# Routing steps spread over two slots, the last batch kept in SBUF, and two tile tables instead of one

### Which function is being tuned?

```python
# x: [8, 512, 128]; sa, ca, ga, sb, cb, gb: modulation per batch, from c
h = layernorm(x) * (1 + ca) + sa
q, k, v = h @ Wq, h @ Wk, h @ Wv                 # 16 heads of 64
attn = softmax(q @ k.T / 4 + rel_bias[buckets])   # 512 x 512 per head
x = x + ga * ((attn @ v) @ Wo)
h = layernorm(x) * (1 + cb) + sb
scores = h @ Wg.T                                 # 8 experts, the best 2 are used
y = (silu(h @ W1[e].T) * (h @ W2[e].T)) @ W3[e].T # hidden width 352
x = x + gb * sum(score_e * y_e for the best two e)
```

### What was edited?

- In the attention part the routing of the batch before is laid out differently over slots 4 and 5. The transposition stands behind the first scores of slot 4, the gate scores behind the third. The best two experts are found in slot 5, in three pieces, and the one-hot is made by eight small operations instead of one with broadcasts.
- `x_out` lives on into the expert part, so the last batch is not loaded from `x1_dram` ahead of its routing. It is loaded later with the others.
- The tile table is made twice. The 49 tiles that the counts of seven batches fill in any case come first (`EARLY`), before the last batch is routed. The other 22 follow from a second table (`LATE`), made in the third pass of the DVE's tile loop.
- SP begins with the row loads after the first table. The eight pad stores and the waits for the last batch's rows stand ahead of tile 49.

```diff
+EARLY = -(-(2 * S * (B - 1) - NE * (P - 1)) // P)
+LATE = TILES - EARLY
...
-                    if b >= 1 and p == 4:
+                    if b >= 1 and p == 5:
                         choose(b - 1)
...
                     exponentials(b, p, 0)
+                    if p == 4 and b >= 1:
+                        modulate_routed(b - 1)
                     exponentials(b, p, 1)
...
-                def top_two(r):
+                def best_scores(r):
...
-                    step(ins)
+                    ins.then_inc(r_max, 1)
+
+                def best_experts(r):
+                    dve.wait_ge(r_max, r + 1)
                     for t in range(NT):
                         ins = nc.vector.max_index(best_at[:, t, :], best[:, t, :], score[:, t, :])
-                    step(ins)
+                    ins.then_inc(r_index, 1)
+
+                def one_hot(r):
+                    dve.wait_ge(r_index, r + 1)
                     step(nc.vector.tensor_copy(best_f[:, :, :], best_at[:, :, 0:2]))
                     dve.wait_ge(r_found, r)
-                    nc.vector.tensor_tensor(
-                        chosen[:, :, :, :], lead_sb[:, 0:NE].unsqueeze(1).unsqueeze(1).to_broadcast([P, NT, 2, NE]),
-                        best_f[:, :, :].unsqueeze(3).to_broadcast([P, NT, 2, NE]), ALU.is_equal).then_inc(r_best, 1)
+                    for t in range(NT):
+                        for k in range(2):
+                            ins = nc.vector.tensor_scalar(chosen[:, t, k, :], lead_sb[:, 0:NE], best_f[:, t, k:k + 1],
+                                                          None, ALU.is_equal)
+                    ins.then_inc(r_best, 1)
...
+                    if p == 5 and b >= 1:
+                        best_scores(b - 1)
                     near_bias(b, p, 0)
...
                     near_bias(b, p, 1)
+                    if p == 5 and b >= 1:
+                        best_experts(b - 1)
...
                     near_bias(b, p, 3)
-                    if p == 4 and b >= 1:
-                        top_two(b - 1)
...
                     if p == 4 and following:
                         normalise(b + 1)
+                    if p == 5 and b >= 1:
+                        one_hot(b - 1)
...
-                    if p == 4 and b >= 1:
-                        transpose_routed(b - 1)
...
                     scores_b(b, p, 1)
+                    if p == 4 and b >= 1:
+                        transpose_routed(b - 1)
                     if outputs:
                         weighted_values(b, p - 1, 0)
-                    if p == 4 and b >= 1:
-                        gate_scores(b - 1)
...
                     scores_b(b, p, 2)
+                    if p == 4 and b >= 1:
+                        gate_scores(b - 1)
...
                 for i in range(TILES):
+                    if i == EARLY:
+                        sp.wait_ge(table_ready, 2)
+                        for e in range(NE):
+                            first = sp.value_load(pad_i[0:1, e:e + 1], min_val=0, max_val=NE * REGION - P)
+                            sp.dma_start(rows_dram[bass.ds(first, P)], pads[e * P:(e + 1) * P]).then_inc(padded, 16)
+                        for j in range(2 * NT):
+                            sp.wait_ge(r_sent[j], 16 * B)
+                        sp.wait_ge(padded, 16 * (NE + 1))
                     first = sp.value_load(off_i[0:1, i:i + 1], min_val=0, max_val=NROWS - P)
...
-                dve.wait_ge(in_last, 16)
                 for t in range(NT):
-                    ins = nc.vector.tensor_scalar(xn[:, t, :], x1[:, B - 1, t, :], rstd[:, t:t + 1],
+                    ins = nc.vector.tensor_scalar(xn[:, t, :], x_out[:, t, :], rstd[:, t:t + 1],
...
+                early_tiles()
                 dve.wait_ge(gate_mm, 1)
...
                 low_rows(0)
                 for i in range(TILES + 1):
+                    if i == 3:
+                        late_tiles()
                     if i + 1 < TILES:
                         low_rows(i + 1)
...
                 pe.wait_ge(table_ready, 1)
                 pe.wait_ge(ext_copied, 2)
+                pe.wait_ge(slots_ready, 1)
                 pe.wait_ge(w_lo, NSLICE)
...
                 for i in range(TILES + 2):
+                    if i == EARLY:
+                        pe.wait_ge(table_ready, 2)
```

More of the change, by code:

```diff
@@ L129, in build @@
         ext = keep("ext", [P, NT, 2, ROW])
+        x_out = keep("x_out", [P, NT, D])
         taken = keep("taken", [P, 2, NT + 1, NE], BF16)
@@ L134, in build @@
                   x1_dram, line_dram, line_bf_dram, far_dram, gate_dram, rows_dram, modT, stats2, eye,
-                  wg_sb, tri_sb, ones, lead_sb, dest_sb, ext, taken, r_sent)
+                  wg_sb, tri_sb, ones, lead_sb, dest_sb, ext, x_out, taken, r_sent)
         experts(nc, ps, w1, w2, w3, route, pads, x1_dram, gate_dram, rows_dram, y_dram, modT, stats2, eye,
-                wg_sb, tri_sb, ones, lead_sb, dest_sb, ext, taken, r_sent, out)
+                wg_sb, tri_sb, ones, lead_sb, dest_sb, ext, x_out, taken, r_sent, out)
 def attention(nc, ps, x, wq, wk, wv, wo, rel_bias, cT, wmod, onehot, pick, ident, flip, wg, tri, route, dest,
               x1_dram, line_dram, line_bf_dram, far_dram, gate_dram, rows_dram, modT, stats2, eye,
-              wg_sb, tri_sb, ones, lead_sb, dest_sb, ext, taken, r_sent):
+              wg_sb, tri_sb, ones, lead_sb, dest_sb, ext, x_out, taken, r_sent):
     with ExitStack() as ctx:
@@ L181, in attention @@
         x_res = sb("x_res", [P, NT, D])
-        x_out = sb("x_out", [P, NT, D])
         mean_var = sb("mean_var", [P, B * NT, 2])
@@ L236, in attention @@
         r_chain = sem("r_chain"); r_norm = sem("r_norm"); r_refined = sem("r_refined"); r_xt = sem("r_xt"); r_mod = sem("r_mod")
-        r_gate = sem("r_gate"); r_score = sem("r_score"); r_best = sem("r_best"); r_taken = sem("r_taken")
+        r_gate = sem("r_gate"); r_score = sem("r_score"); r_best = sem("r_best"); r_max = sem("r_max"); r_index = sem("r_index"); r_taken = sem("r_taken")
         r_back = sem("r_back"); r_ext = sem("r_ext"); r_rank = sem("r_rank"); r_place = sem("r_place")
@@ L785, in slot @@
                         high_tokens(b + 1)
-                    if p == 4 and b >= 1:
-                        modulate_routed(b - 1)
                     if p == 5 and b >= 1:
@@ L1332, in experts @@
 def experts(nc, ps, w1, w2, w3, route, pads, x1_dram, gate_dram, rows_dram, y_dram, modT, stats2, eye,
-            wg_sb, tri_sb, ones, lead_sb, dest_sb, ext, taken, r_sent, out):
+            wg_sb, tri_sb, ones, lead_sb, dest_sb, ext, x_out, taken, r_sent, out):
     with ExitStack() as ctx:
@@ L1368, in experts @@
         total = sb("total", [P, NE])
-        count = sb("count", [1, NE])
+        base = sb("base", [1, 2])
+        count = sb("count", [1, 2, NE])
         over = sb("over", [1, NE, MAXT + 1])
-        tiles_of = sb("tiles_of", [1, NE])
+        full = sb("full", [1, NE])
+        done = sb("done", [1, NE + 1])
+        left = sb("left", [1, NE])
         before = sb("before", [1, NE, NE])
@@ L1374, in experts @@
         gap = sb("gap", [1, NE])
-        past = sb("past", [1, TILES, NE])
-        past_gap = sb("past_gap", [1, TILES, NE])
+        past = sb("past", [1, EARLY, NE])
+        past_gap = sb("past_gap", [1, EARLY, NE])
         exp_f = sb("exp_f", [1, TILES])
@@ L1398, in experts @@
         c_row = route_sb[0:1, 113 + TILES:113 + 2 * TILES]
-        in_x1 = sem("f_in_x1"); in_last = sem("f_in_last")
+        in_x1 = sem("f_in_x1")
         in_w12 = [sem(f"f_in_w12_{j}") for j in range(NSLICE)]
@@ L1432, in load_x1 @@
                     sp.dma_start(x1[:, b, :, :], x1_dram[b].rearrange("(t p) d -> p t d", p=P)
-                                 ).then_inc(in_last if b == B - 1 else in_x1, 16)
-                load_x1(B - 1)
+                                 ).then_inc(in_x1, 16)
                 sp.dma_start(route_sb[:, :], route).then_inc(in_consts, 16)
@@ L1445, in _ @@
                 sp.wait_ge(table_ready, 1)
[L1446 to L1451, removed]
-                for i in range(TILES):
+                for i in range(TILES):
+                    if i == EARLY:
[6 more added lines that the diff above has]
+                        sp.wait_ge(padded, 16 * (NE + 1))
                     first = sp.value_load(off_i[0:1, i:i + 1], min_val=0, max_val=NROWS - P)
@@ L1459, in _ @@
                     if i == RING:
-                        for b in range(B - 1):
+                        for b in range(B):
                             load_x1(b)
@@ L1563, in step, with tile_table @@
                     dve.wait_ge(chain, steps[0])
+                def tile_table(n, first):
+                    tiles = slice(first, first + n)
+                    step(nc.vector.tensor_tensor(
+                        before[:, :, :], c_before, left[:, :].unsqueeze(1).to_broadcast([1, NE, NE]), ALU.mult))
```

(58 more changed lines are left out.)

### What did one profiled run look like?

How to read it: one execution, slowest core, us unless ns; L and a number is a source line. 1 busy time by engine, 2 the same in 40 slices (tenths; PEclk the granted TensorE clock), 3 DMA queues, 4 the chain that set the end, 5 groups by cost and what they waited for, 6 DMA issues and landing times. The chain is left out here.

```text
span 1336.4 us, 19896 instructions
## 1 busy us (share of the span) xinstructions
PE 1206.5 (90%) x5619; PEld 708.9 (53%) x5619; DVE 954.7 (71%) x2466; ACT 663.0 (50%) x1081; POOL 748.3 (56%) x596
## 2 busy tenths in 40 slices
PE   4779999999999999999999999999999982599991
PEld 1354446444644464455445544654464432489991
DVE  5567885888588858876886788587858755356665
ACT  3536555555455546554556455555545542244440
POOL 1025663756576756675757666675657664334441
PEclk9689999999999999999999999999999996789996
DMA  7744452644364545554454444454536415422226
GB/s 202 229 101 103 103 129 65 150 108 109 81 148 97 115 93 122 115 131 93 113 115 113 113 109 99 107 127 97 120 84 149 99 28 187 121 60 64 65 62 199
DMA packets 112385, 151.23 MB, mean 113 GB/s; under 512 B 16668, under 2 KB 56492, under 8 KB 112200
## 3 DMA queue, kind: packets, MB, share of 16 engines
q1 hardware_dynamic: 107960, 141.04, 44.3%
q0 software_dynamic: 4320, 8.92, 2.0%
HBM read 35.12 MB, written 15.08 MB: 38 GB/s over the span
## 5 line engine op out<-in xcount | busy, mean ns | idle before, releaser
L583 POOL TENSOR_TENSOR half_sum<-probs 128x1024 f32<-128x1024 f32 x128 | 304.3, 2378 | 243.5 <-ACT probs L728 229.4
L886 DVE CUSTOM_DVE_ANT_0 ps<-ps,bias_qk 128x512 f32<-128x512 f32 x512 | 349.4, 705 | 69.5 <-PE ps L1126 59.9
L728 ACT ACTIVATE probs<-ps 128x1024 f32<-128x1024 f32 x256 | 256.6, 1022 | 83.5 <-DVE ps L897 79.3
L1200 PE MATMUL ps<-probs,v_sb 128*64 128x512 f32 x1024 | 279.6, 627 | 3.9 <-DVE o_sb L913 3.9
L897 DVE TENSOR_TENSOR ps<-ps,bias_kq 128x218 f32<-128x218 f32 (+1 forms) x512 | 197.0, 437 | 113.1 <-PE ps L1183 110.8
L1126 PE MATMUL ps<-kab,qa 128*128 128x512 f32 x512 | 211.5, 452 | 15.0 <-DVE row_max L886 14.5
L1126 PEld LDWEIGHTS ps<-kab,qa 128*128 128x128 f32 x512 | 91.5, 188 | 233.3 <-DVE row_max L886 131.2
L588 POOL TENSOR_TENSOR key_sum<-half_sum 128x512 f32<-128x512 f32 x128 | 183.3, 1432 | 55.1 <-PE ps L1220 46.2
L1171 PE MATMUL ps<-qa,kab 128*128 128x512 f32 x512 | 160.2, 414 | 2.8 <-ACT probs L728 2.8
L1183 PE MATMUL ps<-qb,kab 128*128 128x512 f32 x512 | 152.7, 400 | 0.0
L1502 POOL DMA_INDIRECT y_dram<-y_sb,rows x71 | 68.0, 958 | 100.2 <-ACT y_sb L1543 100.2
(11 more groups left out here) (212 smaller groups left out, 1826.0 us busy)
## 6 DMA issues: line engine op xcount, KB each, us to landing
kab<-k_hi SPq DMA_DIRECT2D x128, 256.0 KB
qa<-q_hi SPq DMA_DIRECT2D x256, 128.0 KB
kab<-k_lo SPq DMA_DIRECT2D x128, 128.0 KB
qb<-q_lo SPq DMA_DIRECT2D x128, 128.0 KB
rows<-rows_dram SPq DMA_DIRECT2D x71, 65.0 KB
y_in<-y_dram SPq DMA_DIRECT2D x8, 512.0 KB, 4.8
bias_qk<-line_bf_dram SPq DMA_DIRECT2D x1, 3584.0 KB, 14.2
w_raw<-w SPq DMA_DIRECT2D x8, 352.0 KB, 6.1
```

Source lines behind the costliest of these rows:

```text
L583: nc.gpsimd.tensor_tensor(half_sum[:, :], pr[:, 0:2, :].rearrange("p t s -> p (t s)"), pr[:, 2:4, :].rearrange("p t s -> p (t s)"), ALU.ad ...
L728: nc.scalar.activation(probs[:, p % 2, h, kt:kt + 2, :], ST[:, kt:kt + 2, :], ACT.Exp).then_inc(p_ready, 1)
L886: nc.vector.tensor_tensor_reduce(out=MX[:, i % 2, :], in0=MX[:, i % 2, :], in1=bias_qk[:, (2 * p + h) % H, off:off + S], scale=1.0, scalar ...
L1200: ins = nc.tensor.matmul(PV[rows(h), :], v_sb[:, kt, n * DK:(n + 1) * DK], probs[:, p % 2, h, kt, :], start=kt == 0, stop=kt == NT - 1)
```

### How long did it take before?

| | |
|---|---|
| median of 3 runs | 1341.3 us (1340.34 to 1341.36) |
| profiled execution | 1338.19 us, its span 1336.4 us |
| busy in the span | PE 90%, DVE 71%, ACT 50%, POOL 56% |
| granted PE clock, mean | 0.956 |
| last operation of the attention part starts, expert part starts | 1111.03, 1114.32 us |
| first expert matmul starts | 1149.40 us |
| DVE, last batch: x normalised to hT | 1117.41 to 1120.55 us |
| DVE, last batch: scores to row slots | 1122.52 to 1126.29 us |
| DVE, tile table | 1126.23 to 1131.48 us |

### What did the forecast say?

The prediction took the alternation of vector engine and TensorE, with slot 4 longest, to bound the attention part, at most 26 us recoverable. Attention 10.5 us plus expert part about 3 us made 13.5 us off 1341.3: 1327.5 us, range 1315 to 1337.

### Did it help?

New time over old: 0.9835, so faster.

| kernel | median | lowest to highest |
|---|---|---|
| before | 1340.82 us (4 runs) | 1340.14 to 1341.36 |
| changed | 1317.43 us (4 runs) | 1316.40 to 1320.98 |

The ratio is 0.9835, with a 95% interval of 0.9819 to 0.9851: 23.4 us faster. The profiled execution took 1317.17 us, against 1338.19 us before, and its span is 1315.4 us.

The account below looks back on a forecast made before the run.

Parts of the forecast that it names:

- The forecast of 1.5 us a batch from slots 4 and 5, 10.5 us in all: Attention part: slot 4 loses the top-two steps, slot 5 receives most; gains 1.5 us a batch, 10.5 us in all.
- the top-two steps: Attention part: slot 4 loses these vector-engine steps, slot 5 receives most, only partly in waits; within the 1.5 us a batch.
- The one-hot operation named in it: Slot 4: a 1.26 us operation among the vector engine's top-two steps that slot 4 loses.
- The forecast of 10.6 us from the hand-over: Hand-over to the experts: 10.1 us plus the 1.32 us wait for x, less about 0.8 us: 10.6 us gained.
- the low weights became the limit, as forecast: Hand-over: rows arrive while the vector engine still works, so the low weights become the limit; takes out 10.1 us.
- The 0.8 us forecast for a longer table: Hand-over: the longer table costs about 0.8 us, taken off the gain there.
- The forecast of 3 us for the pad stores at tile 49: Tile 49: pad stores take 9.55 us and some 2 us to land; most is hidden, an estimated 3 us left.
- the ring of eight tiles: Tile 49: the ring hides most of the pad stores' 9.55 us and some 2 us of landing, 3 us left.
- The forecast's 2 us for landing: Tile 49: the pad stores take some 2 us to land, after 9.55 us of issuing.
- The forecast of 4.6 us for the late table: Third tile: the late table holds the vector engine 4.6 us, when TensorE has little to work ahead on.
- 3 us had been forecast: Expert part: after the later costs and some friction of the later row transfers, it keeps about 3 us.
- The way to the other side: Slot 5 as long as slot 4 was, later stalls cost 15 us against 10.6 gained: about 1346 us; slower 0.04.

### Why was the prediction right in direction and too small in size?

**The main cause.** The attention part lost 17.6 us of the 21.0 us between the two profiled executions, and with the new attention part alone the kernel already took 1320.2 us against 1338.4 us. Before, DVE found the best two experts in slot 4 ahead of row maxima that PE was waiting for, and PE stood still 1.8 us in each of seven batches, 12.9 us in all. With these steps put back into slot 4 in their old form, and the choice on POOL with them, the wait came back as 12.8 us and the kernel took 1330.7 us in place of 1317.4 us.

**The forecast of 1.5 us a batch from slots 4 and 5, 10.5 us in all, was the term that was mis-sized: it was 18.3 us.** It was read from one batch, and that batch was one in which the clock had stayed up. There it holds: slots 4 to 6 took 17.35 + 13.97 + 14.57 = 45.89 us before and take 14.92 + 14.56 + 14.91 = 44.39 us now, 1.5 us less, or 10.5 us for seven batches. But in four of the seven batches before, the granted clock fell after the 1.8 us gap (windows of 0.92 to 0.99), and slots 4 and 5 together took 32.7 to 32.8 us there, in place of the 31.3 us of the batch that was read. That makes 5.7 us. In the four kernels without the gap the clock fell in these two slots in none of 28 batches. Another 1.7 us came at the end of the attention part, where the same 16 matmuls took 5.35 us before and 3.65 us after. That part is luck and not the change: the run with the pad stores spread has the same attention code and took 5.35 us there. 10.5 + 5.7 + 1.7 = 17.9 us of the 18.3 us by which the time from the first to the last residue refinement (an operation that DVE does once in every slot) shrank (989.39 to 971.07 us).

**Which part of the rearrangement does it.** With only the order on PE and ACT put back, slot 4 grew by 0.57 us a batch, 4.0 us in all. With only the top-two steps put back it grew by 2.02 us; slots 5 and 6 gave back 0.68 us of that, which leaves 9.4 us over seven batches, 2.8 us of it from two batches in which the clock fell. So the forecast was right to put the top-two steps first. The one-hot operation named in it (it marks the two chosen experts of each row) is no cheaper in the new form, 1.17 us against 1.26 us; it gains by its place. Whether the old form would do as well in the new place was not tried, but it may do better: one operation of the same shape (128x64) takes 0.22 us in the hand-over, where POOL is idle, and the eight small ones take 1.17 us while POOL is idle too. In slot 4 the old form stood beside a POOL operation (534.07 to 535.33 us).

**The forecast of 10.6 us from the hand-over was right in its mechanism, and it was 12.8 us.** The wait between the ready weights and the first row tile shrank from 10.1 to 0.37 us, and the low weights became the limit, as forecast. Missed was that the early table starts in the 1.97 us in which DVE had waited for the gate scores, so that DVE is done some 2 us earlier. The 0.8 us forecast for a longer table was 0.1 us (5.37 us against 5.25 us).

**The forecast of 3 us for the pad stores at tile 49 failed; it was 11.8 us.** The step said that the ring of eight tiles hides most of the 9.55 us of issuing. But a row buffer comes free only when its tile's result has been stored (the kernel waits for `y_sent`). When SP began with the pads at 1220.06 us, PE had work until 1225.72 us, less than three tiles, and then it ran dry for 8.69 us. Then the clock had fallen to 1.2 GHz, and the next two tiles took 4.04 and 3.04 us in place of 2.07 us each. With the pad stores spread over tiles 12 to 33 the gap was gone and the kernel took 1307.2 us. The eight stores in a row were the cause: 10.17 us of issuing, and 1.4 us of waiting for them to land. That run took away both, so the split goes by the trace. The forecast's 2 us for landing stand in none of the rows that it names; the traces have 2.2 us before and 2.1 us now from issue to landing.

**The forecast of 4.6 us for the late table was wrong in another way.** This second part of the tile table, made in the third pass of DVE's tile loop, takes DVE 4.1 us, and PE does wait 2.6 us for it, but tile 9 started 24.06 us after tile 0 in the changed kernel and 24.47 us before: its rows come behind the loads of x in both, and the table falls into that time. So the table cost nothing here; in two other runs with the same expert part tile 9 started 25.05 and 23.46 us after tile 0. Tiles 9 and 10 even took 2.0 us less, since the clock was at its higher level (1.00 granted; 0.50 over tile 9 before). That is partly luck: in those two runs the clock was low at tile 9 (0.55 and 0.70), and these two tiles took only 0.6 and 0.4 us less than before. The forecast did not reckon with a stop that the tile loop already held.

So the expert part brought 12.8 - 9.5 = 3.3 us where 3 us had been forecast, by errors that cancelled, and the attention part brought the rest. The terms of the forecast add up to 1327.8 us, where 1327.5 us was written. The way to the other side, with slot 5 as long as slot 4 had been, did not come: slot 5 took 14.5 us, 0.6 us more than in a batch of before in which the clock stayed up (13.9 us).

### What carries over to other kernels?

Small operations of one engine are worth moving when another engine waits behind them. The wait alone does not give the value: here part of the 1.8 us a batch came back in the slots that took the steps, and low-clock work behind the wait added to it. So read it over all repetitions of the loop: one repetition can be the lucky one, and the granted clock beside it tells. A ring hides a pause of the engine that fills it only for as many buffers as are really free at that moment; count them from the event that frees a buffer, and spread extra transfers over the loop. A new wait ahead of an existing stop can cost nothing, as the late table did here.

### What did the runs show of the hardware?

The same idle time of PE did not always lower its clock. At the end of the attention part PE waits 3.93 to 3.95 us in every trace, and the 16 matmuls behind it took 3.65 us in two of them and 5.35 us in four. The changed kernel and the one with the pad stores spread, whose attention parts are the same code:
```profile
1078.64 3.65 PE L1214 MATMUL ps<-probs,v_sb 128*64 128x512 f32 x16 [3.93 <-DVE o_sb L915]
```
```profile
1078.81 5.35 PE L1214 MATMUL ps<-probs,v_sb 128*64 128x512 f32 x16 [3.94 <-DVE o_sb L915]
```
So 1.7 us of a difference between two runs can be luck. After the 1.8 us gap in slot 4 the clock fell in four of seven batches of one execution and in two of seven of another, and without that gap in none of 28 batches. The Trainium skill ("TensorE: Matmul & The Clock Gate", Part 1: The HAM clock gate) says that at the start of one and the same kernel the number of slow matmuls differs from run to run. These traces show the like behind a gap late in the kernel, with 5.35 and 3.65 us.

SP took 10.17 us to issue eight stores whose addresses come from registers, 1.27 us each. In the spread form a single one shows 0.54 to 0.63 us of issuing, but 1.31 to 1.67 us pass from its start to the next row load. So spreading did not make the stores cheaper for SP; it put them where PE did not wait.
